# Adjacency loads moved behind x's transposes, layer 2's first adjacency load ahead of the last byte store, and one block for two paths

**Profiler page.** How to read it: one execution, slowest core, us unless ns; L and a number is a source line. 1 busy time by engine, 2 the same in 40 slices (tenths; PEclk the granted TensorE clock), 3 DMA queues, 4 the chain that set the end, 5 groups by cost and what they waited for, 6 DMA issues and landing times.

```text
span 1004.6 us, 17047 instructions
## 1 busy us (share of the span) xinstructions
PE 960.5 (96%) x5248; PEld 513.2 (51%) x5248; DVE 745.0 (74%) x1878; ACT 612.1 (61%) x762; POOL 181.2 (18%) x495
## 2 busy tenths in 40 slices
PE   5789999999999999999999999999989999999984
PEld 3445555555555555555555555555444454444573
DVE  4568898898988989889898898988963544455464
ACT  4557788787888888888888878888741000000010
POOL 1002231421213313233132331322120000000000
PEclk9998999999999999999999999999989999999998
DMA  9927999989988889889998899988791244422400
GB/s 247 213 95 178 227 249 210 267 218 203 243 218 246 226 203 241 221 236 231 206 240 231 220 240 207 247 230 210 168 203 36 65 100 100 99 70 61 95 27 23
DMA packets 372033, 182.11 MB, mean 181 GB/s; under 512 B 352544, under 2 KB 361760, under 8 KB 361760
## 3 DMA queue, kind: packets, MB, share of 16 engines
q1 hardware_dynamic: 372000, 181.70, 74.1%
HBM read 72.35 MB, written 20.97 MB: 93 GB/s over the span
## 4 chain that ended last, share of the span: by engine, by line
PE 91%; DVE 4%; DMA 2%; issue 1%; ACT 1%; SPq 0%; DVEq 0%
PE s_E L435 33%; PE s_O L448 21%; PE s_E L493 19%; PE s_O L450 11%; PE s_E L485 2%; PE s_E L389 2%; PE s_E L534 2%; DMA s_M<-s_PT 2%; DMA s_A<-in_adj_dram 0%; DVE s_M L929 0%; DVE s_negs L947 0%; PE s_E L407 0%; PE s_O L407 0%; DMA s_x<-in_x_dram 0%; DVE s_sup L884 0%
## 5 line engine op out<-in xcount | busy, mean ns | idle before, releaser
L448 PE MATMUL s_O<-s_sup,s_PT 128*128 128x512 f16 x1024 | 337.4, 381 | 4.9 <-DVE s_x L1026 4.9
L435 PE MATMUL s_E<-s_hT,s_hI 128*128 128x512 f16 x1536 | 336.7, 379 | 0.9 <-DVE s_logits L888 0.9
L450 PE MATMUL s_O<-s_sup,s_PT 128*128 128x256 f16 x1024 | 280.4, 274 | 0.0
L435 PEld LDWEIGHTS s_E<-s_hT,s_hI 128*128 128x128 f16 x1536 | 150.1, 98 | 179.2 <-issue 1.3
L493 PE MATMUL s_E<-s_M,s_hT 128*128 128x512 fp8e4 x896 | 197.5, 379 | 0.1
L675 ACT ACTIVATE s_M<-s_M,s_negmax 128x1024 f32<-128x1024 f32 x128 | 145.5, 1137 | 57.0 <-DVE s_negmax L924 57.0
L448 PEld LDWEIGHTS s_O<-s_sup,s_PT 128*128 128x128 f16 x1024 | 100.6, 98 | 127.3 <-issue 7.8
L863 DVE SCALAR_TENSOR_TENSOR s_junk<-s_A 128x1024 f16<-128x1024 f32 x128 | 157.4, 1230 | 3.9 <-DMA s_A<-in_adj_dram 3.9
L917 DVE CUSTOM_DVE_ANT_0 s_M<-s_E,s_negs 128x1024 f32<-128x1024 f32 x128 | 156.4, 1222 | 0.3 <-issue 0.3
L685 ACT ACTIVATE s_M<-s_M 128x1024 f16<-128x1024 f32 x96 | 101.5, 1057 | 67.4 <-DVE s_M L929 56.1
L493 PEld LDWEIGHTS s_E<-s_M,s_hT 128*128 128x128 f16 x896 | 87.6, 98 | 100.8 <-issue 0.4
(11 more groups left out here) (123 smaller groups left out, 715.4 us busy)
## 6 DMA issues: line engine op xcount, KB each, us to landing
s_A<-in_adj_dram SPq DMA_DIRECT2D x64, 1024.0 KB, 5.1
adj<-s_U SPq DMA_DIRECT2D x16, 1024.0 KB, 5.1
s_x<-in_x_dram SPq DMA_DIRECT2D x8, 512.0 KB, 4.3
out_dram<-s_A SPq DMA_DIRECT2D x32, 128.0 KB, 1.7
s_PT<-s_M SPq DMA_TRANSPOSE x96, 4.5
s_PT<-s_X SPq DMA_TRANSPOSE x32, 4.4
s_PT<-in_L_gnn_edge_w_dram SPq DMA_DIRECT2D x1, 256.0 KB, 3.8
s_PT<-in_L_gnn_weight_dram SPq DMA_DIRECT2D x1, 256.0 KB, 4.0
```

The costliest lines, as they stand in the source:

```text
L435: last = nc.tensor.matmul(E[w % NE][:, half * CH:(half + 1) * CH], hI[:, b, s, k, :], hT[:, m, k, col:col + CH], start=(n == 0), stop=(n = ...
L448: nc.tensor.matmul(O[b][:, :], PT[:, w, t * P:(t + 1) * P], sup[:, j, :], start=(j == 0), stop=False)
L450: last = nc.tensor.matmul(O[b][:, 0:D], PT[:, w, PC + t * P:PC + (t + 1) * P], sup[:, j, 0:D], start=False, stop=(j == NB - 1))
```

**Old kernel.**

| what | before |
|---|---|
| median of three runs | 1007.56 us |
| lowest and highest | 1007.49, 1008.85 us |
| the profiled execution, its time | 1006.54 us |
| its span | 1004.6 us |
| TensorE matmuls busy | 960.5 us (96%) |
| VectorE busy | 745.0 us (74%) |
| ScalarE busy | 612.1 us (61%) |
| mean granted TensorE clock | 0.987 |

**Reference program.**

```python
def reference(x, adj, W0, b0, node_w, edge_w, W1, b1):   # x 4096x256, adj 4096x4096 of 0 and 1, weights 256x256, all float32
    node_att = softmax(x @ node_w, axis=0)
    h = x @ edge_w
    e = where(adj > 0, h @ h.T, -9e15)
    l0 = adj * (node_att * softmax(e, axis=1)) @ (x @ W0) + b0
    x = layernorm(x + l0)                                # no scale, no shift, eps 1e-5
    A = adj + eye(4096)
    d = sum(A, axis=0) ** -0.5                           # 0 where infinite
    l1 = tanh((d[:, None] * A * d[None, :]) @ x @ W1.T + b1)
    return layernorm(x + l1)
```

**Change tried.** In the opening, group 0's transposes are queued before the third x load; the two halves of block row 0's adjacency go behind the transposes of group 6 and around those of group 7, the biases behind them; the buffers for x's halves become six instead of two; W1 is split into halves before h of group 4 instead of after the first masks. Behind the first row maximum, VectorE takes the support of groups 4 and 5 ahead of its first check of the next adjacency row, and ScalarE takes groups 6 and 7 one step earlier. At the change of layers, the first transposed load of adjacency bytes is issued ahead of the last store of bytes. In the last group of layer 2 the linears start six tiles later, and the last two linears run their high terms before the low half is made. The flag is made and loaded by all engines during layer 2, and one block holds both paths.

```diff
...
-        xs = [PT[:, 2 + b, :].rearrange("p (s n) -> p s n", s=2) for b in range(2)]
+        spare = [PT[:, 2, :], PT[:, 3, :]] + [room[:, b * 2 * PC:(b + 1) * 2 * PC]
+                                              for room in (negs.rearrange("p w n -> p (w n)").bitcast(F16),
+                                                           U.bitcast(F16)) for b in range(2)]
+        NX = len(spare)
+        xs = [room.rearrange("p (s n) -> p s n", s=2) for room in spare]
...
-        block = ctx.enter_context(nc.Block())
...
             load_group(1)
+            transpose_group(0)
             load_group(2)
-            transpose_group(0)
             load_group(3)
             transpose_group(1)
             load_group(4)
-            for b, (dest, source) in enumerate(((b0_sb, b0), (b1_sb, b1))):
-                sp.dma_start(dest[:, :], bass.AP(source.tensor, source.offset, [[0, P], [1, D]])
-                             ).then_inc(b_loaded[b], 16)
             sp.dma_start(w1_sb.rearrange("p (o d) -> p o d", d=D), w1.rearrange("(o p) d -> p o d", p=P)
                          ).then_inc(w_loaded, 16)
             transpose_group(2)
             load_group(5)
-            for h in range(2):
-                sp.dma_start(A[:, h, :], adj_halves[0, h]).then_inc(a_loaded[h], 16)
             transpose_group(3)
             load_group(6)
             transpose_group(4)
             load_group(7)
-            for g in range(5, NG):
-                transpose_group(g)
+            transpose_group(5)
+            transpose_group(6)
+            sp.dma_start(A[:, 0, :], adj_halves[0, 0]).then_inc(a_loaded[0], 16)
+            transpose_group(7)
+            sp.dma_start(A[:, 1, :], adj_halves[0, 1]).then_inc(a_loaded[1], 16)
+            for b, (dest, source) in enumerate(((b0_sb, b0), (b1_sb, b1))):
+                sp.dma_start(dest[:, :], bass.AP(source.tensor, source.offset, [[0, P], [1, D]])
+                             ).then_inc(b_loaded[b], 16)
...
-            store_pair(NB - 1, pair_rows(NB // 2 - 1))
...
-            sp.wait_ge(u_stored, 16 * (NB // 2))
+            sp.wait_ge(u_stored, 16 * (NB // 2 - 1))
             load_transposed(0, pair_rows(0))
+            store_pair(NB - 1, pair_rows(NB // 2 - 1))
             for w in range(W):
                 transpose_piece(NB - 1, 1, w)
             load_transposed(1, pair_rows(1))
+            sp.wait_ge(u_stored, 16 * (NB // 2))
...
+            sp.wait_ge(flag_ready, 1)
+            bad["sp"] = sp.value_load(flag[0:1, 0:1], min_val=0, max_val=1)
...
-                    if jj == 7:
+                    if jj == start:
...
-                    if jj >= 7 and (jj - 7) % 6 == 0 and linears:
+                    if jj >= start and (jj - start) % 6 == 0 and linears:
                         linear(*linears.pop(0))
...
-            aggregate_pair(0, [(NB - 8 + c, c) for c in range(4)])
-            aggregate_pair(1, [(NB - 4 + c, 4 + c) for c in range(2)])
-            pe.wait_ge(hb_split, 2 * (NQ + 1))
-            for c in range(2, 4):
-                linear(NB - 4 + c, 4 + c)
+            aggregate_pair(0, 7, [(NB - 8 + c, c) for c in range(4)])
+            aggregate_pair(1, 13, [(NB - 4 + c, 4 + c) for c in range(2)])
+            last_terms = [(k, s, m) for s, m in ((0, 0), (0, 1), (1, 2)) for k in range(KD)]
+            pe.wait_ge(lin_biased, NB - 2)
+            for n, (k, s, m) in enumerate(last_terms):
+                if m == 0:
+                    pe.wait_ge(hb_high, 2 * NQ + k + 1)
+                elif s == 1:
+                    pe.wait_ge(hb_split, 2 * NQ + k + 1)
+                for c in range(2, 4):
+                    last = nc.tensor.matmul(LIN[c % 2], hm16_rows[:, 1, s, k, c // 2, c % 2, :], w16[:, m, :, k, :],
+                                            start=(n == 0), stop=(n == len(last_terms) - 1))
+                    if n == len(last_terms) - 1:
+                        last.then_inc(lin_ready, 1)
+            pe.wait_ge(flag_ready, 1)
+            bad["pe"] = pe.value_load(flag[0:1, 0:1], min_val=0, max_val=1)
...
+                if g >= NX:
+                    act.wait_ge(xt_loaded[g - NX], 32)
+                nc.scalar.activation(xs[g % NX][:, 0, :], x1[:, g * GR:(g + 1) * GR, :].rearrange("p r d -> p (r d)"),
...
+            high_x(7)
+            act.wait_ge(w_loaded, 64)
+            nc.scalar.activation(w1_halves[0], w1_sb, ACT.Copy, scale=W1_SCALE).then_inc(w1_split, 1)
             high_h(4)
-            high_x(7)
+            high_h(5)
+            high_h(6)
+            for g in range(2, 6):
+                act.wait_ge(xt_loaded[g], 32)
             act.wait_ge(a_loaded[0], 16)
             negate(0, 0, first=True)
-            high_h(5)
+            high_h(7)
             negate(0, 1, first=True)
-            high_h(6)
             act.wait_ge(a_loaded[1], 16)
             negate(0, 2, first=True)
-            high_h(7)
             negate(0, 3, first=True)
             for h in range(2):
                 to_bytes(0, 0, h, first=True)
-            act.wait_ge(w_loaded, 64)
-            nc.scalar.activation(w1_halves[0], w1_sb, ACT.Copy, scale=W1_SCALE).then_inc(w1_split, 1)
...
+            act.wait_ge(w1_split, 2)
             high_part(0, 0, 0, first=True)
             high_support(5)
             exps(0, 0, 2)
+            high_support(6)
             high_part(0, 0, 1)
-            high_support(6)
             exps(0, 0, 3)
+            high_support(7)
             high_part(0, 0, 2)
-            high_support(7)
             high_part(0, 0, 3)
...
-            low_h(4)
             low_x(7)
-            for g in range(5, NG):
+            dve.wait_ge(w1_split, 1)
+            nc.vector.scalar_tensor_tensor(out=w1_halves[1], in0=w1_sb, scalar=W1_SCALE, in1=w1_halves[0],
+                                           op0=ALU.mult, op1=ALU.subtract, accum_out=w1_guard[:, :]
+                                           ).then_inc(w1_split, 1)
+            for g in range(NG // 2, NG):
...
-            dve.wait_ge(w1_split, 1)
-            nc.vector.scalar_tensor_tensor(out=w1_halves[1], in0=w1_sb, scalar=W1_SCALE, in1=w1_halves[0],
-                                           op0=ALU.mult, op1=ALU.subtract, accum_out=w1_guard[:, :]
-                                           ).then_inc(w1_split, 1)
-            for w in range(W):
-                low_support(NG // 2 + w)
-                if w < HW:
-                    check(1, w)
-                low_part(0, 0, w)
+            low_support(4)
+            low_support(5)
+            low_part(0, 0, 0)
+            low_support(6)
+            check(1, 0)
+            low_support(7)
+            low_part(0, 0, 1)
+            check(1, 1)
+            low_part(0, 0, 2)
+            low_part(0, 0, 3)
...
+            dve.wait_ge(bad_all, 1)
+            nc.vector.tensor_copy(flag[:, :], guard[:, 5:6]).then_inc(flag_ready, 1)
+            dve.wait_ge(flag_ready, 1)
+            bad["dve"] = dve.value_load(flag[0:1, 0:1], min_val=0, max_val=1)
             links[0] = before2 + per_group * (NQ - 3)
...
-            dve.wait_ge(bad_all, 1)
-            nc.vector.tensor_copy(flag[:, :], guard[:, 5:6]).then_inc(flag_ready, 1)
-            dve.wait_ge(flag_ready, 1)
...
-            with sp.If(sp.value_load(flag[0:1, 0:1], min_val=0, max_val=1) != 0):
+            with sp.If(bad["sp"] != 0):
+                sp.sem_inc(left_split, 1)
+                sp.wait_ge(left_split, 5)
...
-    with nc.sbuf_tensor("flag", [P, 1], I32) as flag:
-        split_path(nc, flag, adj8, x, adj, w0, b0, node_w, edge_w, w1, b1, out)
-        general_path(nc, flag, x, adj, w0, b0, node_w, edge_w, w1, b1, out)
+    with (nc.sbuf_tensor("flag", [P, 1], I32) as flag, nc.semaphore("left_split") as left_split,
+          nc.Block() as block):
+        bad = {}
+        split_path(nc, block, bad, flag, adj8, x, adj, w0, b0, node_w, edge_w, w1, b1, out)
+        general_path(nc, block, bad, left_split, x, adj, w0, b0, node_w, edge_w, w1, b1, out)
...
```

More of the change, by code:

```diff
@@ L41, in rows, with split_path @@
     return t[:, bass.ds(i, 1), :].rearrange("p a d -> p (a d)")
-def split_path(nc, flag, adj8, x, adj, w0, b0, node_w, edge_w, w1, b1, out):
+def split_path(nc, block, bad, flag, adj8, x, adj, w0, b0, node_w, edge_w, w1, b1, out):
     N, D = x.shape
@@ L250, in transpose_group @@
                 sp.wait_ge(x_high, g + 1)
-                sp.dma_start_transpose(xT[g][:, 0, :, :, :].rearrange("p r k n -> p (r k) n"), xs[g % 2][:, 0, :]
+                sp.dma_start_transpose(xT[g][:, 0, :, :, :].rearrange("p r k n -> p (r k) n"), xs[g % NX][:, 0, :]
                                        ).then_inc(xt_loaded[g], 16)
                 sp.wait_ge(x_split, g + 1)
-                sp.dma_start_transpose(xT[g][:, 1, :, :, :].rearrange("p r k n -> p (r k) n"), xs[g % 2][:, 1, :]
+                sp.dma_start_transpose(xT[g][:, 1, :, :, :].rearrange("p r k n -> p (r k) n"), xs[g % NX][:, 1, :]
```

(39 more changed lines are left out.)

**Estimate beforehand.** The prediction took TensorE to bound the kernel in the middle, so that the opening's losses are lost in full. Its terms summed as 9 + 1.6 + 2 = 12.6 us, giving 995.0 us, between 990.0 and 1001.0 us.

**Effect.** New time over old: 0.985, so faster.

The changed kernel takes 992.61 us (median of four runs, 990.88 to 996.51) against 1008.2 us for the kernel before, measured again beside it. The ratio is 0.985, with a 95% interval of 0.9821 to 0.9879. The forecast was 995.0 us, between 990.0 and 1001.0 us. The profiled execution took 990.88 us, its span is 989.1 us against 1004.6 us: 15.5 us less.

What follows compares the result with a forecast made beforehand.

Steps and rivals of the forecast that it cites:

- The opening: Start of the kernel: 9 us back, 4 us of the first loss and 5 us of the second.
- The waits that the forecast named: Opening: TensorE waits 3.75 us for the transposes of x's fourth group, later 4.80 us for VectorE, itself 3.90 us in a check.
- Up to the first row maximum: Opening, first loss (3.75 us wait and 1.7 us of slower matmuls): 4 us counted back.
- Behind the row maximum: Opening, second loss (4.80 us wait for VectorE and slower matmuls behind it): 5 us counted back.
- the premise that, once the second block row's scores start, TensorE sets the pace: Middle: from 82.31 us TensorE hardly stops until layer 2, so whatever the opening loses is lost in full.
- The change of layers: Queueing layer 2's adjacency earlier gives next to nothing, 0.4 us at most.
- Layer 2's last group: The 2.53 us wait disappears, yielding about 1 us because of VectorE's row tails; early high terms give 0.6 us more.
- The end: Last stores' issue to span's end, 7.5 us: one block ended and flag loads made early save about 2 us, an estimate.
- The other side: Late adjacency becomes the new wait, TensorE's clock falls, opening gains nothing: 1010 us; slower by over 0.2% had chance 0.03.

**Why the forecast held, and which of its terms did not.**

The time moved from 1008.2 to 992.61 us, the forecast was 995.0 us. The kernel became faster because idle time went, not work (TensorE is busy 957.7 us against 960.5 us), and it went in three parts of like size and a small one: of the 15.5 us by which the profiled span shrank, 4.8 us lie in the opening, 4.6 us at the change of layers, 4.6 us behind VectorE's last normalisation and 1.5 us in layer 2's last group. The forecast had 9, at most 0.4, 2 and 1.6 us for them. The direction was reasoned; that the time came within 2.4 us of the forecast was in good part luck, as an opening priced 4.2 us too high and two other terms priced about 7 us too low together made up for each other in part.

**The opening, forecast 9 us, measured 4.8 us.** The waits that the forecast named were the right ones; the size of one and a premise on the other were not.

- Up to the first row maximum 4 us were forecast and 1.8 us came (65.69 to 63.88 us). The forecast saw that the eighth group's transposes would stand behind a megabyte of adjacency, and priced it too low: TensorE waited 3.27 us for them, and in that execution the twelve matmuls behind took 5.30 us instead of 2.76 us. With the adjacency put behind all of x's transposes the row maximum was ready at 59.52 us, 4.4 us sooner, and the kernel took 989.47 us. So that place in the queue alone cost about 3.1 us of the time in the medians; all four runs of that kernel lie below all four of the changed one.
- Behind the row maximum 5 us were forecast. TensorE's next scores did start 5.4 us earlier, counted from the row maximum (16.6 us became 11.2 us), but only 3.0 us were left at block row 31. The step that failed is the premise that, once the second block row's scores start, TensorE sets the pace and an earlier start is kept in full. VectorE sets it for a while. From the row maximum to block row 31 it takes 636.4 us in five kernels with the new order (the changed kernel, and those with the byte store first at the change of layers, with two blocks, with the flag loaded late, and with the adjacency behind all of x's transposes), whether TensorE ran the scores of block row 1 in about 12.2 us, in part at the lower clock, or, in two of them, at the higher clock with a 0.70 us wait in between. In those two it then waits 1.34 us for VectorE's masks in the scores of block row 2, and 0.52 us in the changed kernel. So of the 5.4 us that TensorE started earlier, 2.4 us were lost again: in the changed kernel's execution 1.7 us to the lower clock and the rest behind VectorE, in those two to waits for VectorE alone. The two lines are from the kernel with the byte store first:

```profile
82.82 2.75 PE L440 MATMUL s_E<-s_hT,s_hI 128*128 128x512 f16 x12 [0.70 <-DVE s_piecemax L942]
...
105.08 2.76 PE L440 MATMUL s_E<-s_hT,s_hI 128*128 128x512 f16 x12 [1.34 <-DVE s_piecemax L942]
```

- Which edit did it: with the old order behind the row maximum the stretch was 637.18 us, with W1 split late as well 639.43 us, against 636.40 us in the changed kernel and 639.41 us before. W1's transposes wait in the SyncE queue for the split, and the next adjacency row stood behind them: splitting W1 early is worth 2.25 us, the new order of VectorE and ScalarE 0.8 us. Both figures hold for an execution in which the scores of block row 1 lost 1.7 us to the lower clock with the early split; how the 3.0 us divide at the higher clock is not shown.

**The change of layers, forecast 0.4 us at most, measured 4.6 us.** This is the largest miss. The forecast passed over the 4.91 us wait of TensorE ahead of layer 1's last product, which the profile before puts down to VectorE's residual of block row 30, an instruction the change doesn't touch. The name was wrong. That residual ends at 730.92 us and TensorE starts at 730.93 us, but what TensorE waited for were the transposes of block row 31, and these stood in the SyncE queue behind layer 2's first adjacency load (issued at 721.50 us, 4.60 us long), which itself waited for the last byte store to land. Behind them stands the second adjacency load, which layer 2's first matmul needs. With that order alone put back, TensorE waits 4.88 us again, now shown as a wait for the DMA transpose, and the stretch takes 40.13 us, the 40.12 us of the kernel before, against 35.51 us. What sets the start of layer 2 is that second load. Counted from the start of block row 31's scores it is issued after 30.9 us before the change, after 31.0 us with the order put back and after 26.6 us in the changed kernel, and it lands 9.0, 8.9 and 8.6 us later; layer 2's first matmul starts 0.2 to 0.3 us behind it in all three. TensorE's own delay is not needed for this. Before the change it finished layer 1 just as the load landed; with the order put back it finished 1.5 us sooner and layer 2 started no sooner. Behind its long wait it ran at the lower clock (granted 0.50, a matmul of 512 columns in 0.63 us instead of 0.38 us) for 5.7 us before the change and for 3.1 us with the order put back, and the stretch was the same; and in the changed kernel, where that wait is gone, it waits 2.65 us for the load. The Trainium skill, "DMA: Bandwidth & Descriptors", section "Anatomy of one DMA — SWDGE (gpsimd) path", says that a semaphore wait happens on the issuing sequencer before dispatch, while DMA engines only consume their queues. The trace of the kernel with the order put back agrees, for DMAs issued from SyncE: the queue issues nothing between the store at 711.79 us and the load at 715.75 us, and the transposes go out at 720.58 us.

**Layer 2's last group, forecast 1.6 us, measured 1.5 us.** The size came out, and the rows fit the reason that was given: the 2.53 us wait ahead of the linears shrank to 0.26 us, yet the stretch is only 1.5 us shorter, as VectorE's row tails end it. The gain is this group's own, since layer 2's first 156 matmuls take 33.83 us in both kernels. No run took back the later start of the linears or the early high terms, so how the 1.5 us divide between them is argued, not shown.

**The end, forecast 2 us, measured 4.6 us.** The 7.28 us behind VectorE's last normalisation became 2.72 us. With two blocks again and the flag loaded early it is 6.46 us and the kernel takes 996.52 us; with one block and the flag loaded at the end it is 4.49 us and 993.47 us. So a second block costs 3.7 us here, and five loads of a flag 1.8 us when nothing hides them. Together that is 5.5 us, more than the 4.6 us gained, so the two must have overlapped in part before the change; no run puts both back. The forecast took the two together for 2 us, without a row to price either.

**The other side** of the forecast was that the late adjacency becomes the new wait and the opening gains nothing, for 1010 us. The adjacency did cost the opening a part of its gain, but by its place ahead of the eighth group's transposes and not by coming late, and the opening still gained 4.8 us.

What stays open: in how many executions the lower clock meets this kernel. Its four runs spread over 5.6 us, and the four runs with the adjacency behind all of x's transposes over 1.2 us; the table of stretches is from the fastest of the four.

**What to carry to other kernels.**

In the SyncE queue here, which issues in program order, every entry waits for the semaphores of those ahead of it. Walk through such a queue at each change of stage, ask of every entry what it waits for and who stands behind it, and put what an engine needs soonest ahead of big loads and of anything that waits for a store to land. When a profile names as the releaser an instruction that ends right before the start it explains, check the program's own waits before believing it: another event may have come at the same moment. It happened twice here, with the 4.91 us wait before the change and with the 1.49 us one at the start of layer 2 when the order was put back, which the profile gave to VectorE as well and which the second load ended. An earlier start of the bounding engine is kept only as far as the engine behind it can follow, so compare the distance between two fixed events in several kernels, as the 636.4 us here, before counting it in full.

**What had not been expected of the hardware.**

The same twelve matmuls behind the same wait took different times from execution to execution. The code up to there is the same in the changed kernel and in those with the byte store first, with two blocks, with the flag loaded late and with the old order behind the row maximum. Behind waits of 3.27, 3.30, 3.40, 3.38 and 3.44 us they took 5.30, 4.30, 4.25, 5.30 and 2.76 us: anything between all at the lower clock (granted 0.50) and none (granted 1.00). The Trainium skill, "TensorE: Matmul & The Clock Gate", Part 1, says of a kernel's start that the number of slow matmuls varies between runs of the same kernel; these rows show the like behind a wait. A wait of this length is thus a lottery of up to 2.5 us here. Whether taking it away steadies the kernel is not shown: the four runs with the adjacency behind all of x's transposes spread over 1.2 us against 5.6 us in the changed kernel, but those with the byte store first, which keep the wait, over 0.4 us. Layer 2 shows the same: its first 156 matmuls take 33.83 us in the changed kernel behind a 2.65 us wait, 35.43 us with two blocks behind one of 2.82 us, and 35.40 us with the old order behind the row maximum, behind one of only 2.60 us.

A second block costing 3.7 us was not expected either; no row of a compute engine shows it, only the gap between the last instruction and the span's end.
